# Message gather of a graph network: edge part and gathered rows added by TensorE through two identity products instead of by VectorE

**Profile.** How to read it: one execution, slowest core, us unless ns; L and a number is a source line. 1 busy time by engine, 2 the same in 40 slices (tenths; PEclk the granted TensorE clock), 3 DMA queues, 4 the chain that set the end, 5 groups by cost and what they waited for, 6 DMA issues and landing times. The chain is left out here.

```text
span 13432.6 us, 182915 instructions
## 1 busy us (share of the span) xinstructions
PE 8026.2 (60%) x42379; PEld 7014.6 (52%) x42380; DVE 5838.6 (43%) x20704; ACT 1981.8 (15%) x5191; POOL 8850.7 (66%) x9107
## 2 busy tenths in 40 slices
PE   4388888886333333533333366666665677777768
PEld 3276666664333333433333355555553577777767
DVE  3365655566222222322222253333335455555544
ACT  0011111111000000000000011111110244444443
POOL 0077777772777777477777737777770477777761
PEclk9955555556555555555555555555555677777778
DMA  0222222220111111111111112222221222222243
GB/s 8 31 57 55 56 55 55 56 56 17 26 26 26 26 26 26 25 26 26 26 26 26 26 38 50 50 50 50 50 48 33 56 53 53 52 52 52 53 46 25
DMA packets 832526, 534.85 MB, mean 40 GB/s; under 512 B 512698, under 2 KB 654312, under 8 KB 830827
## 3 DMA queue, kind: packets, MB, share of 16 engines
q0 software_dynamic: 279040, 233.47, 11.4%
q1 hardware_dynamic: 552954, 295.63, 8.3%
HBM read 439.75 MB, written 88.35 MB: 39 GB/s over the span
## 5 line engine op out<-in xcount | busy, mean ns | idle before, releaser
L1926 POOL DMA_INDIRECT att_got<-rows,att_idx x2064 | 1963.2, 951 | 595.8 <-issue 542.8
L936 POOL DMA_INDIRECT src_table<-l_row_window,l_at x1664 | 1894.5, 1139 | 548.5 <-issue 467.2
L1257 POOL DMA_INDIRECT l_got<-rows,l_window x1664 | 1673.8, 1006 | 503.8 <-issue 503.0
L1257 POOL DMA_INDIRECT l1a_ring<-rows,l1a_window x1664 | 1617.6, 972 | 503.9 <-issue 502.1
L1257 POOL DMA_INDIRECT l1b_ring<-rows,l1b_window x1664 | 1616.9, 972 | 503.8 <-issue 502.4
L1303 PE MATMUL l1a_total<-l1a_ring,l1a_onehot 128*128 x3520 | 807.4, 421 | 1389.8 <-DMA l1a_ring<-rows,l1a_window 1386.1
L1303 PE MATMUL l1b_total<-l1b_ring,l1b_onehot 128*128 x3520 | 807.4, 421 | 1379.5 <-DMA l1b_ring<-rows,l1b_window 1375.7
L1303 PEld LDWEIGHTS l1a_total<-l1a_ring,l1a_onehot 128*128 128x128 f32 x3520 | 767.2, 330 | 1430.0 <-issue 1430.0
L1303 PEld LDWEIGHTS l1b_total<-l1b_ring,l1b_onehot 128*128 128x128 f32 x3520 | 767.2, 330 | 1419.7 <-issue 1419.7
L1957 PE MATMUL att_flipped<-ident,att_got 128*97 128x128 f32 x2064 | 442.5, 351 | 693.1 <-DMA att_got<-rows,att_idx 604.6
L1332 DVE TENSOR_TENSOR l1a_onehot<-dst_local,iota_row 128x1024 f32<-128x1024 f32 x220 | 269.5, 1225 | 1310.4 <-PE l1a_total L1303 1309.8
(11 more groups left out here) (380 smaller groups left out, 14321.9 us busy)
## 6 DMA issues: line engine op xcount, KB each, us to landing
att_Tt<-T SPq DMA_DIRECT2D x2064, 32.5 KB
ea<-l_made SPq DMA_DIRECT2D x208, 256.0 KB
l_attr<-ea SPq DMA_DIRECT2D x208, 256.0 KB
l_ring<-in_edge_attr_dram SPq DMA_DIRECT2D x207, 256.0 KB
att_got<-rows,att_idx POOLq DMA_INDIRECT x2064
src_table<-l_row_window,l_at POOLq DMA_INDIRECT x1664
l1a_ring<-rows,l1a_window POOLq DMA_INDIRECT x1664, 2.5
l1b_ring<-rows,l1b_window POOLq DMA_INDIRECT x1664, 2.5
```

The lines of the kernel that those rows point to most:

```text
L936: pool.indirect_dma_start(src_table, bass.IndirectOffsetOnAxis(ap=at[r % 2][:, t:t + 1], axis=0), row_window[r // HALF][:, r % HALF * J + ...
L1257: pool.indirect_dma_start(to(r)[:, t, 0:D], None, rows, bass.IndirectOffsetOnAxis(ap=at, axis=0)).then_inc(arrived[r % GB], 16)
L1926: pool.indirect_dma_start(got[k][:, t, 0:D], None, rows, bass.IndirectOffsetOnAxis(ap=idx[k][:, t:t + 1], axis=0)).then_inc(gathered[k], 16)
```

**Timings so far.**

| what | us |
|---|---|
| median of 3 runs (13378.33 to 13402.91) | 13383.0 |
| the profiled execution's own time | 13434.66 |
| its span | 13432.6 |
| GpSimd busy in the span | 8850.7 (66%) |
| TensorE busy in the span | 8026.2 (60%) |
| VectorE busy in the span | 5838.6 (43%) |
| message stage, first to last gather issued | 7895.8 to 10078.2 |
| TensorE busy in that stretch | 1413.68 |
| VectorE busy in that stretch | 728.94 |
| GpSimd busy in that stretch | 1679.28 |

**Task.**

```python
def _gine_conv(x, src, dst, edge_attr, We, be, Wm, bm, eps):
    ea = jax.nn.silu(edge_attr @ We + be)                       # made earlier, read back from DRAM
    msg = jax.nn.silu(jnp.maximum(x[src] + ea, 0.0) @ Wm + bm)
    agg = jax.ops.segment_sum(msg, dst, num_segments=x.shape[0])
    return agg + (1.0 + eps) * x
```

**Change tried.**

`join` and its semaphore are gone. `flip` issues four products of the edge part with the identity as soon as the edge part is there, then waits for the gathered rows and issues four products of these with the identity into the same PSUM bank, accumulating. The load of the edge part waits for `flip_ready` in place of `joined`.

```diff
-            joined = sem("joined")
...
                 def flip(v, r, turn):
-                    pe.wait_ge(joined, v + 1)
-                    frm = got[r % GB]
+                    b = r % GB
+                    pe.wait_ge(attr_loaded[b], arrival(r, turn, 16))
                     wait(pe, turned_ready, v - 1)
+                    to = flipped[r % 2]
                     for t in range(J // 2):
-                        ins = pe.transpose(flipped[r % 2][:, t, :], frm[:, 2 * t:2 * t + 2, :].rearrange("p t f -> p (t f)"), s["ident"][:])
+                        pe.matmul(to[:, t, :], attr[b][:, 2 * t:2 * t + 2, :].rearrange("p t f -> p (t f)"), s["ident"][:], start=(t == 0), stop=False, skip_group_check=True)
+                    pe.wait_ge(arrived[b], arrival(r, turn, 16 * J))
+                    for t in range(J // 2):
+                        ins = pe.matmul(to[:, t, :], got[b][:, 2 * t:2 * t + 2, :].rearrange("p t f -> p (t f)"), s["ident"][:],
+                                        start=False, stop=(t == J // 2 - 1), skip_group_check=True)
                     ins.then_inc(flip_ready, 1)
...
-                def join(v, r, turn):
-                    b = r % GB
-                    dve.wait_ge(attr_loaded[b], arrival(r, turn, 16))
-                    dve.wait_ge(arrived[b], arrival(r, turn, 16 * J))
-                    dve.tensor_tensor(got[b][:], got[b][:], attr[b][:], ALU.add).then_inc(joined, 1)
-
...
-                    if kind == "message":
-                        for v in lagged(u, r, turn, 0, TILE_GROUPS):
-                            join(*v)
...
-                        wait(sp, joined, u - GB + 1)
+                        wait(sp, flip_ready, u - GB + 1)
```

**After the run.** The kernel needs nearly the same time, 0.21% less.

| | before | after |
|---|---|---|
| median of 20 runs each, us | 13400.19 | 13371.12 |
| ratio, 95% interval | | 0.9979 (0.9972 to 0.9986) |
| span of the profiled execution, us | 13432.6 | 13363.8 |
| message stage, first to last gather, us | 2182.4 | 2143.9 |
| mean granted TensorE clock in that stage | 0.51 | 0.59 |

The change makes the kernel 0.21% faster, 29 us. The 20 runs of before have a median of 13400.19 us, 17 us above that of their first three, so the change is judged by the ratio. Of the 68.8 us between the two spans, 33.5 lie ahead of the stage, in parts that the change doesn't touch. They are put down to scatter between executions: the 20 runs of before span 46 us, and in a later execution of the kernel before, with one edit in the message stage, that stage began at 7869.4 us in place of 7895.8. 38.5 us lie in the message stage.

What follows compares the result with a forecast made beforehand. GpSimd was taken to bound the message gather at 10.47 us for each of 208 groups, with TensorE still fitting. The moved comparison was to give 0 to -10 us, for a forecast of 13374 us, range 13310 to 13450.

Steps and rivals of the forecast that it cites:

- GpSimd sets the pace: Message gather: 1664 gathers busy 1673.8 us, idle 503.8 us, all issue; 10.47 us for each of 208 groups.
- the 0.69 us join hides under it: VectorE's join in the message stage hides under GpSimd's pace, so removing it gives nothing by itself.
- The holds by VectorE: Message stage: gathers beginning during large VectorE operations take 1.45 or 1.43 us instead of 0.94; 0.50 us per group.
- True products: TensorE's flip: eight single instructions, 2.08 us, for a true product, against four, 1.11 us, before.
- TensorE's cycle of 10.0 to 10.1 us: TensorE's cycle per group with the edge half, just under GpSimd's 10.47 us, so TensorE should still fit.
- the 10.1 us said: Floor per message group were the stretch of gathers gone: 208 x -0.37 = -77 us.
- The comparison starts about 8.15 us after landing: VectorE's one-hot comparison, no longer queued behind a join, starts with the end of the sums and ends at 9.36.
- Gathers begin on the landing's beat: GpSimd gathers begin every 1.25 us; the eighth, at about 8.75 us, would be stretched by about 0.45 to 0.5 us.
- the comparison's cost hardly moves: VectorE's comparison in the message stage moves, its cost hardly: 208 x (0 to -0.05) is 0 to -10 us.
- The time: Whole kernel: 13374 us, range 13310 to 13450; faster by over 0.2% 0.36, within 0.34, slower 0.30.

**Why the kernel got a little faster, and where the forecast missed.**

The cause first. In the message stage GpSimd, which issues eight gathers per group of 1024 edges, sets the pace. It waits for no engine's semaphore. But a gather (or index copy) that begins while VectorE runs an operation with two inputs in SBUF is held almost to the end of that operation. Before, this cost 103.0 us in the stage: 81.3 in the one-hot comparison of 1.22 us and 21.6 in the join of 0.69. The change removed the join. With that the comparison no longer had to queue behind it until the next rows had landed, and began 8.08 us after a flip in the median, in place of 10.35; of this, TensorE's added work accounts for the last 0.98 us, as a comparison without it began at 7.10. Held time fell to 54.5 us on gathers, and 10.8 us appeared on index copies. The stage went from 2182.4 to 2143.9 us, the kernel from 13400.19 to 13371.12, ratio 0.9979 (0.9972 to 0.9986).

That the holds are the cause is shown four ways. Stage less holds is 2079.4 us before and 2078.6 after, and 2078.5 to 2079.5 in all five variants (in one of them with 0.8 us of held copies taken off too). With one comparison input in PSUM, at unchanged length, no gather was held, the stage took 2080.2 us and the kernel 0.9932 of before (0.9916 to 0.9949). With an idle addition as large as the join put back on VectorE alone, holds rose to 96.9 us and the gain was gone, 1.0007 (0.9998 to 1.0017). And with the edge products left out (the edge part missing from the messages), so with neither join nor added TensorE work, the comparison met the eighth gather in most groups, holds came to 119.0 us, and the kernel was slower than before: 1.0022 (1.0013 to 1.0032).

The 38.5 us are those of one pair of profiled executions, the 29 us those of the medians. The difference of 9.5 us lies within the scatter of single executions (46 us before, 43 us after, from the lowest to the highest).

The Trainium skill, "SBUF — State Buffer", section "Who interferes with whom", states that a VectorE instruction with two SBUF inputs contends with a GpSimd instruction that reads SBUF, and one with at most one SBUF input outside its two-port modes doesn't. The runs agree on both: the longest gather took 1.78 us in the kernel before and 2.00 us after the change, where the comparison reads two SBUF inputs, and 0.975 us where one of them lay in PSUM. The same section says that `tensor_reduce` on trn2 never contends; no run here shows that.

Point by point:

- *GpSimd sets the pace, and the 0.69 us join hides under it.* Right, in that its idle time stayed 503.8 us and all issue. That removing the join gives nothing by itself is only half right. Its own holds were 21.6 us, and an idle addition of its size, put back, cost the kernel the whole gain.
- *The holds by VectorE cost 0.50 us per group and are what can move.* Right: 103.0 / 208 = 0.495. A held gather resumes 0.12 us ahead of the operation's end, though, not at it.
- *True products cost 2.08 us a half where transposes cost 1.11, and TensorE's cycle of 10.0 to 10.1 us still fits.* Right in the sizes at the lower clock (2.02 and 2.08 us) and in the outcome. It missed that the clock would rise: TensorE's busy time in the stage went from 1413.68 to 1830.96 us and its mean granted clock from 0.51 to 0.59. In 55 of the 208 groups the edge half took 1.11 us, at 2.4 GHz. The floor was lower than the 10.1 us said: with nothing held a group took 10.00 us.
- *The comparison starts about 8.15 us after landing.* Right for about 60% of the groups (126), where the median is 8.08 us after the flip. In the other 82, where the clock had risen on the way, it mostly came 5.6 to 7.2 us after.
- *Gathers begin on the landing's beat, so one is held 0.45 to 0.5 us in every group, and the comparison's cost hardly moves: 0 to -10 us.* This step failed: the gathers' holds fell by 48.5 us, from 0.50 to 0.26 us per group (54.5 / 208). Three things were left out of the sum.
  - *Feedback.* In the 126 groups with the comparison at about 8.08 us, the gather in its way is the first of the next group (98 times; the other times index copies or the eighth gather). It is issued while the last group's rows are still on their way, so holding it pushes all later gathers, but not the landing, from which the comparison is timed. In the next round the gather in the way therefore comes later by that hold, nearer to the end of the comparison. Holds of 0.35 and 0.05 us alternate for long stretches; two in a row add up to 0.36 us on average, over 76 such pairs. These groups cost 0.21 us each, 26.2 us in all.
  - *The risen clock.* In the other 82 groups the comparison began earlier and met the sixth, seventh or eighth gather, or slipped between two. There 46 gathers were held, some for 1 us, at 0.33 us per group, 26.8 us in all. That this too came to less than 0.5 is a matter of where the comparison happened to land, and no part of the feedback. What is left of the 54.5 us is spread thinly over the other gathers.
  - *Index copies.* Nineteen of the 26 in the stage met a comparison, and the holds on copies, 10.8 us, gave part of the gain back.
- *The time.* 13374 us was forecast and 13371 measured, but from a start of 13383 where the runs beside the change read 13400: the forecast gain was 9 us, the measured one 29. The nearness of the time is luck: the start was 17 us too low and the gain 20 us too small, and the two errors cancel.

The variant without edge products is the control for the feedback: there the held gather is the eighth itself, on which the landing depends, so nothing was given back and 0.57 us per group (119.0 / 208) stayed.

The join's holds differ much between kernels: 45 before and 131 once the comparison was in pieces. The traces show where the line lies. It is 0.044 us after the start of the join or of the idle addition: the 145 gathers of three kernels that began up to there were not held, and the 310 that began later in it were. Left open is why the join's start falls on one side or the other, as the landing of the rows sets it to a few hundredths of a microsecond. Nor is it settled why, of the gathers that begin just as a piece of the comparison does, some are held to the end of the train and others not at all.

**What to carry to other kernels.**

When GpSimd paces a stage with indirect DMAs and waits for no semaphore, look at the spread of one gather's duration, not its mean: a few of 1.4 us among many of 0.94 meant here that VectorE was in the way. Moving or splitting the VectorE work is a gamble: with the comparison in pieces the changed kernel came to 0.56% under before, but the kernel before got 0.15% slower. Putting one of the two inputs in PSUM removed the holds; together with this change that gave 0.68%, where the change alone gave 0.21%. It was not run on the kernel before, where the join reads two SBUF buffers as well. When a hold must be placed, place it behind the last gather of a group, where it delays the beat but not the landing: here 0.21 us per group stayed in that place, against 0.57 on the eighth gather.

**What the runs showed of the hardware.**

- With starts this close, a hair decides who is held, and the line is sharp. A join or idle addition that began up to 0.044 us ahead of a gather left it at 0.94 us and took 0.72 to 0.77 us itself in place of 0.69; one that began further ahead held the gather. In the kernel before with the comparison in pieces, the join below began 0.02 us ahead; another, 0.09 us ahead, at 9007.36, held its gather for 0.49.

```profile
9050.78 0.74 DVE L1329 TENSOR_TENSOR l_got<-l_got,l_attr 128x512 f32<-128x512 f32 x1 [5.92 <-DMA l_got<-rows,l_window]
9050.80 0.94 POOL L1258 DMA_INDIRECT l_got<-rows,l_window  x1 [0.30 <-issue]
```

- Back-to-back VectorE operations can hold a gather as one: eight pieces, 1.70 us together, held 131 of 206 gathers to the end of the train in one kernel. All 206 began within 0.02 us of a piece's start. In another kernel most of 261 gathers began in the middle of a piece, and none of those was held for more than 0.15 us.
- `add`, VectorE's addition of the sums to the totals, with one input in PSUM, held none: 244 gathers began in it before, 250 after.
- TensorE's mean granted clock in the stage was 0.51 of full speed before, with 1413.68 us of work in it, and 0.59 after, with 1830.96. In the variant with an input in PSUM it was 0.64, and the same eight products took 2.08 us in one group (1.2 GHz) and 1.16 us in the next (2.4 GHz):

```profile
9008.93 2.08 PE L1284 MATMUL l_flipped<-ident,l_got 128*128 128x128 f32 x8 [5.07 <-DMA l_got<-rows,l_window]
...
9017.72 1.16 PE L1284 MATMUL l_flipped<-ident,l_got 128*128 128x128 f32 x8 [1.61 <-DMA l_got<-rows,l_window]
```
